# Score units ordered by half of the heads, with fewer maxima ahead of the first unit

**Profile.** The page is one execution under the profiler, slowest core; times in us unless marked ns, Lnnn a source line. Parts: engine busy times, 40 slices in busy tenths (PEclk is TensorE's granted clock), DMA queues, the critical chain, the costliest instruction groups (busy, mean ns, idle before and its releaser), DMA issues.

```text
span 233.3 us, 4751 instructions
## 1 busy us (share of the span) xinstructions
PE 196.7 (84%) x1874; PEld 142.6 (61%) x1874; DVE 157.9 (68%) x351; ACT 126.3 (54%) x198; POOL 91.6 (39%) x153
## 2 busy tenths in 40 slices
PE   8981989987879897899687888999829999999991
PEld 4641656654637565667554574778616878787890
DVE  5791999999598997627987757597640463683014
ACT  4820487765444447765756794785233755664220
POOL 5208133225557356644996525610491030030003
PEclk9996799999976999999999999999986999999997
DMA  5399568861000000105130032200000000000001
GB/s 165 93 240 226 166 186 216 213 226 33 2 1 3 3 0 5 31 6 176 34 155 3 0 112 75 90 0 3 0 0 0 0 1 3 0 14 33 3 0 45
DMA packets 13774, 14.93 MB, mean 64 GB/s; under 512 B 1592, under 2 KB 11064, under 8 KB 13368
## 3 DMA queue, kind: packets, MB, share of 16 engines
q1 hardware_dynamic: 12696, 13.71, 20.2%
q10 hardware_dynamic: 1056, 0.92, 1.8%
HBM read 12.33 MB, written 2.29 MB: 63 GB/s over the span
## 4 chain that ended last, share of the span: by engine, by line
PE 45%; DVE 29%; DMA 7%; POOL 6%; ACT 6%; issue 4%; ACTq 1%; SPq 1%; POOLq 0%; DVEq 0%
PE ps L734 18%; DVE mq L1318 14%; PE ps L637 5%; PE ps L719 4%; DVE mr L1321 4%; DMA k_st<-k_way 3%; DVE R L1348 3%; PE ps L595 3%; PE ps L575 2%; PE ps L554 2%; PE ps L679 2%; POOL flat L1157 2%; PE ps L758 2%; PE ps L701 2%; POOL silu L1193 1%
## 5 line engine op out<-in xcount | busy, mean ns | idle before, releaser
L734 PE MATMUL ps<-hid,h_upper 128*128 128x512 f32 x128 | 42.4, 413 | 6.2 <-DVE hid L1475 5.4
L1318 DVE TENSOR_REDUCE mq<-ps 128x2 f32<-128x512 f32 x64 | 41.0, 681 | 7.5 <-PE ps L554 7.5
L554 PE MATMUL ps<-k_st,q_st 128*128 128x256 bf16 x128 | 25.1, 295 | 10.6 <-DMA k_st<-k_way 5.8
L734 PEld LDWEIGHTS ps<-hid,h_upper 128*128 128x128 f32 x128 | 23.8, 193 | 13.3 <-DVE hid L1475 6.6
L1172 POOL TENSOR_SCALAR rstd<-mv 128x2 f32<-128x2 f32 x12 | 2.7, 223 | 62.5 <-DVE mv L1418 62.3
L933 ACT ACTIVATE poth<-ps 128x512 f32<-128x512 f32 x32 | 19.0, 594 | 12.1 <-DVE ps L1345 12.0
L734 PE MATMUL ps<-hid,h_lower 128*128 128x512 f32 x64 | 25.5, 398 | 0.0
L1157 POOL COPY flat<-q_st 128x512 bf16<-128x512 bf16 x32 | 21.9, 692 | 4.8 <-PE ps L498 4.2
L918 ACT ACTIVATE R<-ps 128x1024 f32<-128x1024 f32 x16 | 16.0, 1026 | 13.5 <-PE ps L531 13.5
L575 PE MATMUL ps<-flat,k_st 128*128 128x128 bf16 x256 | 20.5, 225 | 3.1 <-ACT poth L933 2.2
L554 PEld LDWEIGHTS ps<-k_st,q_st 128*128 128x128 bf16 x128 | 11.0, 120 | 19.6 <-DVE mq L1318 11.7
(11 more groups left out here) (153 smaller groups left out, 401.5 us busy)
## 6 DMA issues: line engine op xcount, KB each, us to landing
k_st<-k_way SPq DMA_DIRECT2D x21, 128.0 KB, 3.4
h_whole<-in_h SPq DMA_DIRECT2D x2, 1024.0 KB, 5.9
q_st<-q_way SPq DMA_DIRECT2D x9, 128.0 KB, 3.4
q_way<-q_part SPq DMA_DIRECT2D x4, 192.0 KB, 4.0
k_way<-k_part SPq DMA_DIRECT2D x4, 192.0 KB, 4.0
slide<-in_relv SPq DMA_DIRECT2D x1, 768.0 KB, 8.3
xT_sb<-in_xT SPq DMA_DIRECT2D x2, 256.0 KB, 3.0
ctx_sb<-in_ctxT SPq DMA_DIRECT2D x1, 512.0 KB, 4.6
```

The source lines that it names most:

```text
L554: last = mm(ps[:, n % 2, e * S:(e + 1) * S], positions(f, b, h), k_st[:, b, h, :], start=True, stop=True)
L734: last = mm(ps[:, BANKS[f][o], :], h_part[layer][m][:, c:c + P], hid[f][:, layer, a, k, :], start=(k == 0 and n == 0), stop=(k == NO - 1 a ...
L1318: v.tensor_reduce(mq[:, at, h:h + 2], ps[:, n % 2, :].rearrange("p (h j) -> p h j", h=2), AX.X, ALU.max).then_inc(nat_read, 1)
```

**Starting point.**

| what | value |
|---|---|
| time, median of 3 runs (lowest to highest) | 234.88 us (233.95 to 235.4) |
| the profiled execution's own time | 235.14 us |
| its span in the profile | 233.3 us, 4751 instructions |
| granted TensorE clock, mean | 0.951 of full speed |
| PE busy | 196.7 us (84%) |
| PE weight load busy | 142.6 us |
| VectorE (DVE) busy | 157.9 us (68%) |
| ScalarE (ACT) busy | 126.3 us (54%) |
| GpSimd (POOL) busy | 91.6 us (39%) |
| L1318, score maxima on DVE | x64, 41.0 us busy, 681 ns each |
| L531, relative scores on PE | x160 (twenty groups of eight), 12.3 us busy |

**Task.**

```python
def _L0_attn_ref(x, Wq, Wk, Wv, Wo, b_o, rel_k_emb, rel_v_emb):      # H=16 heads, dk=8, MAX_REL=32
    Q = (x @ Wq.T).reshape(B, S, H, dk)
    K = (x @ Wk.T).reshape(B, S, H, dk)
    V = (x @ Wv.T).reshape(B, S, H, dk)
    rel_idx = jnp.clip(pos[None, :] - pos[:, None], -MAX_REL, MAX_REL) + MAX_REL
    scores = jnp.einsum('bihd,bjhd->bhij', Q, K) * inv_sqrt_dk
    scores = scores + jnp.einsum('bihd,ijd->bhij', Q, rel_k_emb[rel_idx]) * inv_sqrt_dk
    attn = jax.nn.softmax(scores, axis=-1)
    ctx = jnp.einsum('bhij,bjhd->bihd', attn, V) + jnp.einsum('bhij,ijd->bihd', attn, rel_v_emb[rel_idx])
    return ctx.reshape(B, S, D) @ Wo.T + b_o
...
x = _layernorm(x + _L0_attn_ref(x, ...))
x = _layernorm(x + _L0_xattn_ref(x, ctx, ctx, mask, ...))            # one head of 128 channels
x = _layernorm(x + _L0_ffn_ref(x, ...))                              # silu gate, gelu(h1), gelu(h2), w3
```

**Patch.** Units go through all batches with the first eight heads, then through all batches with the last eight (`unit`), and `k_st` is laid out by half of the heads. The stacking transfers go by half: the first half of tile 0's queries and keys first, two batches in one transfer for most of the keys; tile 1's queries are stacked behind the cross-attention's weights. A shift (`turn_shift` to `place_shift`) takes two batches of half the heads, and is placed when the eight maxima of half a tile are done. 14 maxima instead of 22 come before the first unit, with tile 0's ten relative groups; tile 1's ten groups go behind units 0 to 12 (`REL_BEHIND`), and the other 18 maxima among units 0 to 17. Of tile 0, the heads' turn, output projection and norm come two to three units later, and the cross scores and all behind them come after the last unit. Cutting the gate weights moves from ahead of the units to units 11 and 12.

```diff
-AHEAD = 22
+AHEAD = 14
+HH = H // 2
 REL_GROUPS = 10
-PAIRS = ([("rel", n) for n in range(2 * REL_GROUPS)] + [("fold", 0), ("kT", 0), ("xv", 0)] +
-         [("unit", q) for q in range(UNITS)] + [("rv", 3), ("rv", 2)])
-def steps_behind(u):
-    first = u - 1 + (u > 3) + (u > 7) + (u > 11)
-    return [step for step in PAIRS[max(first, 0):first + (2 if u in (3, 7, 11) else 1)] if step[0] != "unit"]
+REL_BEHIND = (0, 1, 2, 4, 5, 6, 8, 9, 10, 12)
 PE_RV = (16, 17)
-TURN_BANK = (7, 2, 2, 2, 2, 2, 2, 7)
+PAIRS = [("rel", n) for n in range(REL_GROUPS)] + [("fold", 0), ("kT", 0), ("xv", 0)]
+for at in range(UNITS):
+    PAIRS.append(("unit", at))
+    if at in REL_BEHIND:
+        PAIRS.append(("rel", REL_GROUPS + REL_BEHIND.index(at)))
+    if at in PE_RV:
+        PAIRS.append(("rv", PE_RV.index(at)))
+PAIRS += [("rv", 3), ("rv", 2)]
+STEPS_BEHIND = [PAIRS[max(u - 3, 0):max(u - 2, 0)] for u in range(AHEAD - 3)] + [PAIRS[8:10], PAIRS[10:11], PAIRS[11:13]]
+TURN_BANK = (7, 7, 7, 2, 2, 2, 2, 7)
 EARLY_SHIFTS = (AHEAD - 1) // G
 def bank_of(what, n):
...
-        CUTS = [("q", 0), ("k", 0), ("q", 1), ("k", 1)]
+        CUTS = [("q", 0), ("k", 0), ("k", 1), ("q", 1)]
         CUT_BANK = (0, 1, 2, 7)
         N_STACK = SLOTS
-        ZEROS = H * P * B // 4
         def unit(q):
-            return q // (B * G), q // G % B, q % G
+            return q // (B * G), q // 2 % B, 2 * (q // (2 * B) % 2) + q % 2
...
+        def keys(b, h):
+            return k_st[:, h // HH, b, h % HH, :]
...
+        def stack_keys(engine, half, b, ip):
...
+                engine.dma_start(k_st[pair_rows(ip, s), half, b],
+                                 k_way[b, K_FIRST[s]:K_FIRST[s] + 2].rearrange(
+                                     "m (d h) t -> (m d) h t", h=H)[:, heads]).then_inc(k_stacked[half][b], 16)
+        def stack_two(engine, half, b, ip):
...
+                engine.dma_start(k_st[pair_rows(ip, s), half, b:b + 2].rearrange("r b h t -> r b (h t)"),
+                                 k_way[b:b + 2, K_FIRST[s]:K_FIRST[s] + 2].rearrange(
+                                     "b m (d e h) t -> e (m d) b (h t)", e=2, h=HH)[half]
+                                 ).then_inc(k_stacked[half][b], 16)
...
             write_queries(0)
             write_keys(0)
-            stack_first(sp, 0)
-            stack_keys(sp, 1)
+            stack_queries(sp, 0, 0)
+            stack_keys(sp, 0, 0, 0)
+            write_keys(1)
+            stack_keys(sp, 0, 1, 0)
+            stack_two(sp, 0, 2, 0)
+            stack_queries(sp, 1, 0)
+            stack_two(sp, 1, 0, 0)
             write_queries(1)
-            write_keys(1)
-            stack_keys(sp, 2)
-            stack_queries(1)
-            stack_keys(sp, 3)
+            stack_two(sp, 1, 2, 0)
+            stack_two(sp, 1, 2, 1)
...
+            stack_second_queries()
             sp.dma_start(g_whole[:, W1:W2], w1).then_inc(ld_gates, 16)
...
-            def place_shift(f):
-                sp.wait_ge(negm_cut, B * (f + 1))
+            def place_shift(f, half):
+                sp.wait_ge(negm_cut, 4 * f + 2 * half + 2)
                 for ip in range(2):
-                    sp.dma_start(m_way[f, ip].rearrange("m c t -> c m t"),
+                    sp.dma_start(m_way[f, half, ip].rearrange("m c t -> c m t"),
                                  mt[:, :, ip].rearrange("c m k b -> c m (k b)")).then_inc(shift_out[f], 16)
-                sp.wait_ge(shift_out[f], 16 * 2)
+                sp.wait_ge(shift_out[f], 16 * 2 * (half + 1))
                 sp.wait_ge(rel_ready, REL_GROUPS * (f + 1))
                 for ip in range(2):
-                    sp.dma_start(q_st[SHIFT_ROWS, f, :, ip].rearrange("r h k b -> r h (k b)"),
-                                 m_way[f, ip].rearrange("m (e h) t -> (m e) h t", e=2)).then_inc(shift_placed[f], 16)
+                    sp.dma_start(q_st[SHIFT_ROWS, f, half * HH:(half + 1) * HH, ip].rearrange("r h k b -> r h (k b)"),
+                                 m_way[f, half, ip].rearrange("m (e h) t -> (m e) h t", e=2)
+                                 ).then_inc(shift_placed[f], 16)
             for f in range(2):
-                place_shift(f)
+                for half in range(2):
+                    place_shift(f, half)
...
             def turn_shift(n):
+                f, half, pair = n // 4, n // 2 % 2, n % 2
                 pe.wait_ge(negm_done, n + 1)
+                if n == 0:
+                    pe.wait_ge(parts_done, len(CUTS))
                 if 1 <= n < EARLY_SHIFTS:
                     pe.wait_ge(negm_copied, n)
-                turn(ps[0:2 * H, shift_bank(n), 0:P], negm[:, n].rearrange("p e h -> p (e h)"),
-                     ident).then_inc(negm_turned, 1)
+                for e in range(2):
+                    last = turn(ps[0:2 * HH, shift_bank(n), e * P:(e + 1) * P],
+                                negm[:, f, half, 2 * pair + e].rearrange("p e h -> p (e h)"), ident)
+                last.then_inc(negm_turned, 1)
...
+                    if g % 2 == 0 and (half, b) in ((0, 0), (0, 1), (0, 2), (1, 0), (1, 2)):
+                        pe.wait_ge(k_stacked[half][b], 16 * N_STACK)
...
-            pe.wait_ge(parts_done, len(CUTS))
+            pe.wait_ge(parts_done, 3)
             for u in range(AHEAD):
                 natural(u)
-                for what, n in steps_behind(u):
+                for what, n in STEPS_BEHIND[u]:
...
             for q in range(UNITS):
-                if q == 25:
+                if q == 27:
                     attention_out(0)
-                if q == 28:
+                if q == 31:
                     cross_q(0)
-                if q == 31:
-                    turn_probabilities(0, 1)
                 scores(q)
                 if q + AHEAD == UNITS:
                     turn_shift(2 * B - 1)
-                if q == G + LAG:
-                    turn_values(0)
+                if q in (6, 10, 14):
+                    turn_values(q // G - 1)
                 if q + AHEAD < UNITS:
                     natural(q + AHEAD)
                 if q >= LAG:
                     values(q - LAG)
-                if q == 11 or 12 <= q < 30 and q % G == 2:
-                    turn_values(1 if q == 11 else q // G - 1)
+                if q in REL_BEHIND:
+                    relative(REL_GROUPS + REL_BEHIND.index(q))
+                if q in (18, 22, 26):
+                    turn_values(q // G - 1)
                 if q in PE_RV:
                     relative_values(0, PE_RV.index(q))
-                if q == 24:
+                if q == 26:
                     turn_heads(0)
-                if q == 27:
+                if q == 30:
                     turn_x(0, 0)
-                if q == 28:
-                    cross_scores(0)
-                if q == 30:
-                    turn_probabilities(0, 0)
+            cross_scores(0)
+            values(UNITS - 2)
             turn_values(6)
+            values(UNITS - 1)
+            turn_probabilities(0, 0)
+            relative_values(1, 1)
+            turn_probabilities(0, 1)
+            turn_values(2 * B - 1)
+            relative_values(1, 0, (0,))
             cross_values(0)
-            values(UNITS - 2)
-            values(UNITS - 1)
-            turn_values(2 * B - 1)
-            relative_values(1, 1)
-            relative_values(1, 0, (0, 1))
+            relative_values(1, 0, (1, 2, 3))
             turn_x(1, 0)
-            relative_values(1, 0, (2, 3))
             gate(0, 0)
             gate(0, 1)
...
-                if u == 17:
-                    copy_gate_weights()
             for q in range(UNITS):
                 if (q + AHEAD) % G == 0 and q + AHEAD <= UNITS:
                     copy_shift((q + AHEAD) // G - 1)
                 if q > G and q % G == LAG - 1:
                     copy_values(q // G - 1)
-                if q == 23:
+                if q == 26:
                     copy_heads(0)
-                if q == 26:
+                if q == 31:
                     copy_x(0, 0)
-                if q == 27:
-                    copy_q(0)
-                if q == 29:
-                    copy_hidden_weights(0, 0)
-                    cross_exp(0, 0)
-                    cross_exp(0, 1)
-                    copy_probabilities(0, 0)
-                if q == 30:
-                    copy_probabilities(0, 1)
                 probabilities(q)
+                if q in REL_BEHIND:
+                    copy_relative(REL_GROUPS + REL_BEHIND.index(q))
+                if q == 11:
+                    copy_gate_weights()
                 if q in PE_RV:
                     copy_relative_values(0, PE_RV.index(q))
-                if q == 30:
-                    copy_hidden_weights(0, 1)
+            copy_q(0)
             copy_values(2 * B - 1)
+            copy_hidden_weights(0, 0)
+            cross_exp(0, 0)
+            cross_exp(0, 1)
+            copy_probabilities(0, 0)
             copy_relative_values(1, 1)
```

(137 more changed lines are left out.)

130 lines of the change are left out of this document (62 added, 68 removed).

**Outcome.** Run time went up by 3.3%.

| | before | changed |
|---|---|---|
| median | 234.97 us (4 runs) | 242.22 us (241.89 to 243.61, 4 runs) |
| ratio, 95% interval | | 1.0326 (1.0274 to 1.0379) |
| span of the profiled execution | 233.3 us | 240.6 us (this execution: 242.38 us) |

The change made the kernel 3.3% slower. Three points in both traces divide the 7.3 us of span into four stretches: the additions on VectorE of units 18 and 31 (`add_relative`) and the first gate on PE.

The account below looks back on a forecast made before the run. It took VectorE's score reductions, first waiting for PE and stacking transfers, to pace the stage before the units, and PE to bound after maximum 32; -3 - 4 - 6 + 6 = -7 us gave 228 us, 8 in 10 between 222 and 234.

Parts of the forecast that it names:

- The start on half of the heads: Stage before the units: half the bytes to stack first, about 3 us off the 6.98 us of stacking transfers.
- The maxima moved among the units fill idle time: Eight maxima and ten relative groups go behind the first score units, overlapped in VectorE's 9 idle us: 4 us off.
- Units of tile 1 freed of the cross-attention: Second tile's units: no cross-attention steps between them, so VectorE's additions wait less for PE, about 6 us off.
- The cross-attention's tail: Behind the last unit: cross scores (1.92 us), exponentials and cross values (1.79 us) delay the first gate, 6 us given back.
- The network is unchanged: Behind the first gate: the network stays as it was, with no term in the sum.
- The prediction's own warning: PE bounds units 0 to 17, nothing won there, uncovered 6 us tail: 238 us; slower by over 1% had 0.10.

**Why the prediction was wrong.**

The forecast was 228 us, faster, with 234 as its upper end; measured were 242.22 us, 3.3% slower. The main cause of the outcome is that tile 0's cross-attention was moved behind the last unit: from the last unit's addition to the first gate of the network 22.0 us pass instead of 11.7. With the cross-attention and the ending of tile 0 ahead of it put back among the units, and nothing else changed, the kernel took 235.8 us instead of 242.2, the same as before (ratio 1.0014). Two further parts, a loss of 5.6 us and a gain of 6.4 us, nearly cancel; the forecast had neither.

- *The start on half of the heads, 3 us off.* The forecast had half of the bytes to stack ahead of the first maximum. The mechanism was right, and the first maximum came 4.8 us earlier. The step missed that the first relative group waits for both halves' queries: VectorE then stood idle for 5.25 us. Moving those groups later did not help (234.4 us with it, 234.1 without), as the idle time came back in front of the first unit.
- *The maxima moved among the units fill idle time, 4 us off.* The filling was there: 3.8 us more of VectorE's work between 90 and 110 us. But the forecast counted it on top of the start, and at unit 18 both together had brought 1.35 us, not 7. VectorE's wait of 4.36 us ahead of the first unit's addition was not in the sum. GpSimd was then cutting the third shift (3.2 us, behind a wait of 4.75 us for the transfer of the first half's shifts), with the first unit's queries behind it in its queue.
- *Units of tile 1 freed of the cross-attention, 6 us off.* The forecast expected units 16 to 31 to be 6 us shorter without the cross steps. This failed in sign: from unit 18's addition to unit 31's they took 32.8 us instead of 29.75. The forecast read the 2.54 us wait ahead of the last unit as the price of the cross steps. In the changed kernel that wait is 3.95 us, as one step of the cross-attention, the query projection, still stands ahead of the last unit and waits for a later norm; unit 24 waited 2.9 us because GpSimd stood for 4.0 us at the load of x, which is issued behind the last placing of shifts. With x loaded early the kernel took 240.1 us instead of 242.2, and this stretch 29.4 us: the late load explains the lengthening, and without it the missing cross steps still won nothing.
- *The cross-attention's tail, 6 us given back.* The right mechanism at half the size: 10.3 us, and 2.9 us more as the gates behind it ran at a granted clock of 0.64. The forecast added up two PE entries, 1.92 and 1.79 us, and left the rest to a guess. What counts is the whole chain over four engines: scores, mask, exponential, turn, copy, values, norm, turn, copy. In the changed kernel it takes 19.6 us from the cross scores to the first gate, of which the cross-attention's own entries on PE are 5.6 us; tile 1's last values and relative values stand between its links. Among units much of each link hides behind a unit's work: putting it back lengthened units 18 to 31 by 5.7 us and shortened the gap by 10.3.
- *The network is unchanged.* Wrong, and the largest miss on the good side. The forecast put this at nothing. The diff also moves three late-ready steps of tile 1 behind early-ready ones: on ScalarE a copy behind a gelu of tile 0, on VectorE a norm behind a cut of tile 0, and on GpSimd reciprocal deviations behind tile 1's mask. The kernel before with these three swaps alone took 228.5 us, 6.4 us less than before (ratio 0.9708). It hid the size of the other losses.

The measured parts, each a difference of medians of two kernels that differ by that part: order in the network -6.4 us (234.9 to 228.5), halves of the heads with 14 maxima ahead and all else that is left +5.6 (to 234.1), late load of x +1.7 (to 235.8; by itself not clear of the noise), later ending and cross-attention behind the last unit +6.4 (to 242.2). Neither the 5.6 us nor the 6.4 us of the network are taken apart by runs. Of the 5.6 us, the traces show 5.5 between units 18 and 31, about half up to the end of a 2.7 us stop of PE ahead of unit 24 and half behind it, where PE runs at half its clock; what starts the stop is read from the program order and was not tested. Neither later relative groups nor 22 maxima ahead (244.6 us) brought them back. The prediction's own warning, nothing won in units 0 to 17 and a tail of 6 us that makes 238 us, named the lost start and the tail but had a chance of only 0.10; that it comes within 4 us of the outcome is in part luck, as it had neither the 5.6 us nor the network's 6.4.

**What to carry to other kernels.**

A dependent chain that hops between engines costs most of its latency where little else runs, and less among independent units; price it by all its links before moving it to the end. On an in-order engine, read for each entry of the queue when its input was ready: an instruction that is ready late ahead of one that is ready early is worth looking for first, and here three such swaps together brought 6.4 us, where the large reordering lost. When a diff holds several parts, price also the lines that look incidental.

**What the runs showed of the hardware.**

GpSimd's operations that cut the shifts take 758 ns on 16 partitions of 256 elements against 466 ns on 32 partitions of 128, the same number of elements, so a cut of four operations went from 2.1 to 3.2 us.

TensorE's granted clock fell from 2.4 to 1.2 GHz in or soon behind stops of PE of 1.9 us (ahead of unit 24, changed kernel with x loaded early), 2.7 us (there, with the cross-attention among the units too), 3.7 us (in the network of the kernel before; 0.70 on average between 169.9 and 181.4 us) and 4.2 us (ahead of unit 24, changed kernel). It stayed at 2.4 GHz behind stops of 1.5 and 1.2 us ahead of units 16 and 17. How long it stayed low did not follow the length of the stop: about 10 us with the stop of 2.7 us, and about 3 us behind that of 4.2 us. Behind a stop of 2.0 us the gates of the changed kernel took 2.9 us longer than before, so that there the low clock cost more than the stop itself.
